# Low-part subtractions on GpSimd given in pieces of 256 columns

### What is the reference?

```python
def _edge_scores(h, a_k):                       # h is x: (8, 1024, 128)
    e = jnp.einsum('bid,bjd->bij', h * a_k[:, 0], h)
    return jax.nn.leaky_relu(e, negative_slope=0.2)
scores = jnp.where(adj == 1, e_0, -9e15)        # then 2: e_1, 3: e_2, 4: e_3
...
alpha = jax.nn.softmax(scores, axis=-1)
x = _layernorm(x + jnp.einsum('bij,bjd->bid', alpha, x), axis=-1)
```

### What was edited?

Each of the three subtractions is given as several instructions on slices, of 256 columns (for `x`, of two blocks of 128 columns, with a last one of a single block). The semaphore is raised by the last piece, so what waits still waits for all of them. Instructions on these lines go from 37 to 82: 14 to 28 for `u_lo`, 15 to 30 for `late_lo`, 8 to 24 for `x_lo`.

```diff
+    PIECE = 2 * P
...
             def split_low_u(r, n, half):
 
-                cols = slice(half * HALF, (half + 1) * HALF)
                 pool.wait_ge(u_ready, due(r, 2 * BATCHES, 2 * n + half - 1))
                 own_turn(pool, r, pool_turn)
-                nc.gpsimd.tensor_tensor(u_lo[:, n % 2, cols], u_sb[:], u_hi[:, n % 2, cols].bitcast(F32),
-                                        ALU.subtract).then_inc(u_lo_ready, 1)
+                for c in range(0, HALF, PIECE):
+                    to = slice(half * HALF + c, half * HALF + c + PIECE)
+                    ins = nc.gpsimd.tensor_tensor(u_lo[:, n % 2, to], u_sb[:, c:c + PIECE],
+                                                  u_hi[:, n % 2, to].bitcast(F32), ALU.subtract)
+                ins.then_inc(u_lo_ready, 1)
...
-                nc.gpsimd.tensor_tensor(late_lo[:], whole, late_hi[:].bitcast(F32), ALU.subtract) \
-                    .then_inc(late_lo_ready, 1)
+                for c in range(0, HALF, PIECE):
+                    ins = nc.gpsimd.tensor_tensor(late_lo[:, c:c + PIECE], whole[:, c:c + PIECE],
+                                                  late_hi[:, c:c + PIECE].bitcast(F32), ALU.subtract)
+                ins.then_inc(late_lo_ready, 1)
...
-                nc.gpsimd.tensor_tensor(x_lo[:, b], x_sb[:, b, LATE:], x_hi[:, b].bitcast(F32), ALU.subtract) \
-                    .then_inc(x_lo_ready, 1)
+                for j0, j1 in ((0, 2), (2, 4), (4, TB - LATE)):
+                    ins = nc.gpsimd.tensor_tensor(x_lo[:, b, j0:j1], x_sb[:, b, LATE + j0:LATE + j1],
+                                                  x_hi[:, b, j0:j1].bitcast(F32), ALU.subtract)
+                ins.then_inc(x_lo_ready, 1)
```

### Where does the old version spend its time?

The page is one execution under the profiler, slowest core; times in us unless marked ns, Lnnn a source line. Parts: engine busy times, 40 slices in busy tenths (PEclk is TensorE's granted clock), DMA queues, the critical chain, the costliest instruction groups (busy, mean ns, idle before and its releaser), DMA issues.

```text
span 264.6 us, 5563 instructions
## 1 busy us (share of the span) xinstructions
PE 253.7 (96%) x1542; PEld 206.8 (78%) x1542; DVE 230.5 (87%) x607; ACT 214.0 (81%) x389; POOL 212.0 (80%) x282
## 2 busy tenths in 40 slices
PE   7978999999999999999999999999999999999991
PEld 6957787878878877887878778788878888788790
DVE  0989879996999989899899979899899978898665
ACT  4599979897898969888897978989699879878623
POOL 1356997978499998999888989999979999996553
PEclk9999999999999999999999999999999999999997
DMA  6999744264376852667547752947628558010104
GB/s 196 331 374 354 255 162 145 92 208 147 124 233 206 267 167 65 220 218 221 159 134 230 228 172 108 277 159 222 214 48 249 167 185 266 4 41 2 40 0 123
DMA packets 34438, 46.41 MB, mean 175 GB/s; under 512 B 1648, under 2 KB 26224, under 8 KB 34416
## 3 DMA queue, kind: packets, MB, share of 16 engines
q1 hardware_dynamic: 34272, 46.14, 54.7%
q10 hardware_dynamic: 144, 0.00, 0.0%
HBM read 41.95 MB, written 4.19 MB: 174 GB/s over the span
## 4 chain that ended last, share of the span: by engine, by line
PE 91%; DVE 4%; ACT 2%; DMA 1%; issue 1%; POOL 0%; DVEq 0%; SPq 0%
PE turned L590 20%; PE S L566 18%; PE mix L617 15%; PE S L574 9%; PE mix L625 6%; PE mix L623 6%; PE mix L624 6%; PE aux L656 2%; PE aux L527 2%; PE S L617 1%; DMA x_turn<-in_x_dram 1%; DVE masked L891 1%; DVE leaky L866 1%; PE mix L514 1%; DVE probsT_lo L952 1%
## 5 line engine op out<-in xcount | busy, mean ns | idle before, releaser
L385 POOL TENSOR_SCALAR adj_sb<-adj_sb 128x1024 f32<-128x1024 int32 x64 | 78.5, 1226 | 20.0 <-DMA adj_sb<-in_adj_dram 8.7
L590 PE MATMUL turned<-ident,probs 128*128 128x128 f32 x512 | 76.7, 273 | 3.0 <-DVE probsT_lo L952 1.6
L590 PEld LDWEIGHTS turned<-ident,probs 128*128 128x128 f32 x512 | 61.3, 140 | 20.1 <-issue 7.4
L773 ACT ACTIVATE probs<-masked,negmax 128x1024 f32<-128x1024 f32 x64 | 74.4, 1162 | 1.5 <-DVE negmax L891 0.9
L765 ACT COPY leaky<-S 128x896 f32<-128x896 f32 (+7 forms) x63 | 40.4, 641 | 22.3 <-PE S L574 15.0
L952 DVE TENSOR_TENSOR probsT_lo<-turned,probsT_hi 128x512 fp32r<-128x512 f32 x64 | 43.9, 686 | 12.4 <-ACT probsT_hi L783 11.6
L866 DVE SCALAR_TENSOR_TENSOR leaky<-S,leaky 128x896 f32<-128x896 f32 (+7 forms) x63 | 45.7, 726 | 8.8 <-ACT leaky L765 8.8
L891 DVE CUSTOM_DVE_ANT_0 masked<-leaky,adj_sb,oldmin 128x896 f32<-128x896 f32 (+6 forms) x56 | 49.6, 886 | 1.3
L783 ACT CAST probsT_hi<-turned 128x512 fp32r<-128x512 f32 x64 | 38.6, 603 | 10.3 <-PE turned L590 9.9
L617 PE MATMUL mix<-probsT,x_sb 128*128 128x512 f32 x90 | 43.6, 593 | 0.0
L878 DVE CUSTOM_DVE_ANT_0 masked<-S,adj_sb 128x128 f32<-128x128 f32 (+6 forms) x56 | 38.0, 678 | 0.0
(11 more groups left out here) (93 smaller groups left out, 430.6 us busy)
## 6 DMA issues: line engine op xcount, KB each, us to landing
adj_sb<-in_adj_dram SPq DMA_DIRECT2D x31, 1024.0 KB, 5.3
x_sb<-in_x_dram SPq DMA_DIRECT2D x8, 512.0 KB, 6.3
out_dram<-normed SPq DMA_DIRECT2D x15, 256.0 KB, 5.4
x_turn<-in_x_dram SPq DMA_DIRECT2D x7, 512.0 KB, 3.8
adj_sb<-in_adj_dram SPq DMA_DIRECT2D x2, 512.0 KB, 5.6
x_turn<-in_x_dram SPq DMA_DIRECT2D x2, 256.0 KB, 3.3
out_dram<-normed SPq DMA_DIRECT2D x2, 128.0 KB, 2.1
a_sb<-in_L_gnn_a_dram SPq DMA_DIRECT2D x3, 0.5 KB, 5.9
```

The lines of the kernel that those rows point to most:

```text
L385: nc.gpsimd.tensor_scalar(mask[:, t % RA], adj_sb[:, t % RA], -1.0, BIG, ALU.add, ALU.mult) \
L590: mm = nc.tensor.transpose(turned[:, half, k * P:(k + 1) * P], probs[:, t % 2, j * P:(j + 1) * P], ident[:])
L773: nc.scalar.activation(probs[:, t % 2], masked[:, t % 2], ACT.Exp, bias=negmax[:, c:c + 1], scale=-1.0, accum_out=rowsum[:, c:c + 1]).then ...
```

### How long did it take before?

| | |
|---|---|
| median of three runs | 268.17 us (267.06 to 270.79) |
| profiled execution | 266.85 us, span 264.6 us |
| TensorE matmul busy | 253.7 us, 96% |
| VectorE busy | 230.5 us, 87% |
| ScalarE busy | 214.0 us, 81% |
| GpSimd busy | 212.0 us, 80% |
| TensorE on the chain that ended last | 91% of the span |

### Faster or slower?

New time over old: 1.0168, so slower.

The kernel with the pieces takes 271.99 us (median of 6 runs, 271.49 to 273.74), the kernel before 267.85 us (median of 6, 266.95 to 270.79). The medians differ by 4.1 us; the ratio is 1.0168, with a 95% interval of 1.0138 to 1.0199, which makes about 4.5 us. The profiled execution took 271.86 us, with a span of 270.0 us against 264.6. The profiled execution of the kernel before (266.85 us) lies at the fast end of its runs, so the two traces show about 1 us more of a loss than the medians.

What follows compares the result with a forecast made beforehand. TensorE, busy for 96% of the span, was taken as the bound; 268.2 + 2.1 for later batch starts - 0.7 credited for VectorE gave 269.6 us. It expected 269.5 us, between 267.2 and 272.0.

Steps and rivals of the forecast that it cites:

- The direction and the place: At batch starts, TensorE's first products wait for u_lo's second half; the change was expected slower, 269.5 us.
- what of the added time is hidden: At batch starts: u_lo came in time in some batches, hiding part; 0.3 us charged for each of seven later batches.
- At most 0.8 us: GpSimd's loop from TensorE back to TensorE: six added instructions cost 0.8 us for each batch at most.
- The price of an instruction: GpSimd's subtractions: about 0.13 us is fixed for each instruction, from 640 columns at 1.58 us and 512 at 1.29.
- The credit for VectorE: VectorE's masking beside late_lo would get in about 0.6 us earlier; credited 0.1 us a batch, 0.7 us.
- The strongest way to the other side: VectorE's earlier maximum starts the loop sooner; batch-start waits vanish, up to 0.6 us for each of seven batches: 264 us.
- the theory: Experiments' starting theory: pieces lengthen GpSimd's work from late_hi to u_lo's second half, for which the batch's first products wait.

### Why was the prediction wrong?

**The main cause.** The pieces made GpSimd's in-order work longer, and TensorE's first products of each batch wait for the second half of `u_lo` at the end of a stretch of that work, which itself starts when TensorE's transposes have been copied (`late_hi`). That stretch grew from 22.05 to 23.26 us in the mean of four batches, and a batch from 30.64 to 31.69 us. TensorE's idle time in front of those products went from 0.2 to 4.6 us, of a span that grew by 5.4 us. With all pieces kept, but with the second half of `u_lo` put ahead of a mask and GpSimd's count of extreme rows left out, the kernel took 265.81 us, against 265.84 for whole subtractions with the same order and the count kept: once `u_lo` comes in time, the pieces cost nothing that can be measured.

**The direction and the place were right.** The forecast was slower, by waits of TensorE at the batch starts for the second half of `u_lo`. It gave 269.5 us, in 267.2 to 272.0; measured were 271.99 us, at the very end of that range, 4.1 us above the kernel before in its medians and not 1.3.

**The step that failed is the size of one term: what of the added time is hidden.** The prediction worked out a fixed cost of 0.13 us for each added instruction, 0.8 us a batch at most, and then charged 0.3 us a batch for seven batches, because some batches began without a wait. No row gave the 0.3 us. Measured were 0.2 us in all up to the start of the third batch (63.58 us instead of 63.36), and then about 1 us for each of the five batches to the start of the last: four of them took 126.74 instead of 122.55 us, 1.05 us each. Two things were wrong in that term.

- There was hardly any slack to hide anything in. TensorE's own pace, seen where no batch start waits, is 30.43 us a batch (121.73 us for four); the kernel before took 30.64. In four kernels that lengthened GpSimd's stretch by 1.33 to 4.83 us over four batches, all but 0.5 to 1.0 us of it reached the time: 0.1 to 0.25 us a batch were hidden, where the prediction hid 0.5. Before the change every second batch did start with little or no wait, but `u_lo` was over only 0.54 and 0.55 us ahead of the products there, against 0.19 and 0.21 us in the others. GpSimd's 22.05 us, some 0.2 us of handing over and the 8.2 us from the first products to the next `late_hi` add up to a loop of 30.4 to 30.5 us, as long as what TensorE needs; this comparison was the one to make.
- "At most 0.8 us" was no upper bound: the stretch grew by 1.21 us a batch. In four batches GpSimd's busy time grew by 4.58 us. A pair of pieces costs 1.42 to 1.44 us instead of 1.29 or 1.30, and three pieces 1.85 instead of 1.58, so 24 added instructions are some 3.3 us. The other 1.3 us are instructions that ran longer for another reason (one `late_lo` took 1.62 us, which VectorE's masking overlapped). VectorE's busy time fell by 1.32 us in the same batches, but this is no exchange of one for the other that the runs bear out: with only `u_lo` and `x_lo` in pieces VectorE's fell by 4.15 us while GpSimd's rose by 2.97. The cause of this part stays open.

**The price of an instruction was right.** 0.13 us for each piece was read from two sizes of whole subtractions; the pieces show 0.12 to 0.15 us. With nothing split, four idle instructions of about 0.2 us a batch on GpSimd brought the kernel to 270.32 us, ratio 1.0108 (1.0080 to 1.0136). That GpSimd's added time is enough, without any splitting, is thereby shown for some two thirds of the loss.

**The credit for VectorE did not come.** The prediction counted 0.7 us in favour, for VectorE getting in earlier. It did get in: masking of 256 columns took 0.59 us in the mean instead of 0.99. But the batch starts came later all the same, and no gain in time is seen. The strongest way to the other side, that an earlier VectorE starts the loop sooner, failed too: in the batch read above, 8.20 us lay between the first products and the next `late_hi` both before and after the change, while GpSimd's part, from `late_hi` to `u_lo`, rose from 22.14 to 23.01 us.

**What the runs corrected in the theory.** It is not the stretch up to `u_lo` alone. With the pieces in and only the mask moved behind `u_lo`, the kernel still took 271.10 us: GpSimd then ran for batch after batch without a wait for another engine, and its program came to 31.7 us, above TensorE's 30.43. With the pieces in and only the count left out, it took 269.28 us, since work behind the count then waited for ScalarE. With both it took 265.81 us: the length of the program and the place of `u_lo` in it had both to be mended. The count was not left out of the kernel with whole subtractions; its batches already run at TensorE's 30.43 us once the mask is moved.

### What carries over to other kernels?

An engine at 80% of the span can still set the pace. Where it is released by the engine thought to be the bound and that engine waits for it in turn, add up the whole loop for one round of the steady state, gaps included, and compare it with what the bound engine needs for a round by itself; compare the other engine's whole program for a round as well. Where these lengths are nearly equal there is little slack, here 0.1 to 0.25 us in 30.4, and what is added to the loop beyond that comes through, even where single waits look like zero. Splitting an instruction costs its fixed part at once, and pays only where the shorter wait it gives to another engine lies on the path that sets the end.

### What did the runs show of the hardware?

Tiny instructions of GpSimd can take several times as long beside VectorE. In the kernel before, a sum of 8 columns took 0.20 us at 136.68 us, and 0.92 us at 105.81 us, beside a masking of 768 columns that had begun at 105.65. The product of two tensors of 8 columns took 0.20 us at 136.52 us; after the change it once ran like this:

```profile
201.65 1.02 DVE L898 CUSTOM_DVE_ANT_0 masked<-leaky,adj_sb,oldmin 128x768 f32<-128x768 f32 x1
201.78 0.95 POOL L455 TENSOR_TENSOR uneven<-uneven,lowered 128x8 f32<-128x8 f32 x1
```

VectorE's masking of 768 columns, with inputs in SBUF, had begun 0.13 us earlier, and GpSimd's instruction ended 0.06 us after it (202.73 and 202.67 us). Where both began at the same moment by the trace, it was VectorE's masking that took long: 1.56 us for 256 columns beside a whole `late_lo` of 1.29 us; it took 0.48 us where it came first. The Trainium skill says of this pair, on the page "SBUF — State Buffer", section "SBUF: two separate sides", that the two engines share a pair of ports as an exclusive lock, and that whichever starts first, a VectorE operation with two SBUF inputs (against a GpSimd operation that reads SBUF) or the GpSimd operation, holds it for the whole instruction. These rows agree with that. By it, pieces could give VectorE an earlier turn and let GpSimd's next piece be the one that waits; what this is worth in time was not measured by itself.
